# Macaron block: denominators by token and head, ELU over two engines, a later range check and a new order

### What does this kernel compute?

```python
x = x + 0.5 * ffn(layernorm(x))      # ffn: down(silu(gate(x)) * up(x)), 256 -> 768 -> 256
x = x + attention(layernorm(x))
x = x + 0.5 * ffn(layernorm(x))

# attention, 16 heads of 16
q_prime = elu(q) + 1.0
k_prime = elu(k) + 1.0
context = q_prime . cumsum(k_prime outer v)
norm = (q_prime * cumsum(k_prime)).sum(d)       # one number per token and head
output = context / (norm + 1e-6)
return output @ out_w + out_b
```

### What was edited?

- Denominators: the product is turned round, so that z is the stationary operand and one column per head the moving one. The result has tokens on partitions and 64 numbers (4 chunks x 16 heads) per half. VectorE adds epsilon and inverts these 64; ScalarE spreads each over the 16 columns of its head; TensorE transposes the result, and ScalarE copies it to where the old inverses stood.
- ELU + 1 is max(exp(min(x, 0)), x + 1) in both. Before: ScalarE x + 1, VectorE the minimum, ScalarE the exponential, VectorE the maximum. After: ScalarE relu(-x), x + 1 and exp(-relu(-x)), VectorE the maximum.
- GpSimd writes only two constants ahead of its program; the others, and the zeros of the value tiles, come behind the first transposes.
- The maxima of the weights, the comparison and the decision move from the first FFN to the end of the last.
- The first gate product of a half takes both high parts first and waits for the low part of its input only in between.
- The step lists of TensorE, VectorE, ScalarE and GpSimd are in a new order, with other PSUM banks.

```diff
@@ GpSimd
+            def rest_of_constants():
+                pool.wait_ge(xt_done, 2)
+                nc.gpsimd.memset(minus_half[:, :], -0.5).then_inc(pool_consts_ready, 1)
...
+                for h in range(2):
+                    for t in range(T):
+                        nc.gpsimd.memset(v_tok[:, h, t], 0.0).then_inc(v_zeroed, 1)
@@ ScalarE
-            def x_plus_one(split, b, h, j):
+            def elu_parts(split, b, h, j):
...
+                nc.scalar.activation(elu_e[:, j % 2, :], src, ACT.Relu, bias=minus_bqk[:, j:j + 1],
+                                     scale=-c_att).then_inc(relu_done, 1)
+                nc.scalar.activation(elu_r[:, j % 2, :], src, ACT.Identity, bias=bqk1[:, j:j + 1],
+                                     scale=c_att).then_inc(lin_done, 1)
+                act.wait_ge(relu_done, b * N_PROJ + (4 * h + j + 1))
+                nc.scalar.activation(elu_e[:, j % 2, :], elu_e[:, j % 2, :], ACT.Exp, scale=-1.0).then_inc(elu_done, 1)
...
-                nc.scalar.activation(den[:, f, :], ps[:, DEN_BANK[h][f], :], ACT.Identity,
-                                     bias=den_eps[:, 0:1]).then_inc(den_copied, 1)
+            def spread_inverse(b, h):
+                act.wait_ge(inverse_done, b * 2 + (h + 1))
+                nc.scalar.activation(inverse_rows.rearrange("p t (h d) -> p (t h) d", d=D),
+                                     inverse[:, :, :].rearrange("p t h -> p (t h)").unsqueeze(2).broadcast_to([P, T * H, D]),
+                                     ACT.Copy).then_inc(inverse_spread, 1)
+            def copy_rden(b, h, i):
...
+                nc.scalar.activation(rden[:, 2 * i:2 * i + 2].rearrange("p t f q -> p (t f q)"),
+                                     ps[:, RT_BANK[h][i], :], ACT.Copy).then_inc(rden_ready, 1)
@@ ScalarE, the order in the first FFN
                 silu_of(b, 1)
-                hi_of_h(split, b, 0)
-                if split:
-                    hi_of_w(wqkv, wqkv16, w_qkv_loaded)
                 silu_of(b, 2)
                 hi_of_h(split, b, 1)
-                if split:
-                    hi_of_w(wo, wo16, w_out_loaded)
                 silu_of(b, 3)
                 hi_of_h(split, b, 2)
-                hi_of_h(split, b, 3)
                 silu_of(b, 4)
                 copy_xt(split, b, 2, 0)
+                hi_of_h(split, b, 3)
+                if split:
+                    hi_of_w(wqkv, wqkv16, w_qkv_loaded)
@@ VectorE
-                nc.vector.tensor_scalar(elu_e[:, j % 2, :], elu_r[:, j % 2, :], 1.0, None, ALU.min).then_inc(min_done, 1)
...
-                nc.vector.reciprocal(rden[:, :, tok], den[:, :, tok]).then_inc(rden_ready, 1)
+                nc.vector.tensor_scalar(den[:, :], ps[:, DEN_BANK[h], 0:T * H], DEN_EPS, None, ALU.add).then_inc(den_taken, 1)
+                own(den_taken, b * 2 + (h + 1))
+                nc.vector.reciprocal(inverse[:, :, :].rearrange("p t h -> p (t h)"), den[:, :]).then_inc(inverse_done, 1)
@@ VectorE, the order in the first FFN
                 gate_times_up(split, b, 1)
                 if split:
-                    lo_of_w(0, wqkv, wqkv16)
+                    biases()
                 gate_times_up(split, b, 2)
                 ln_apply(b, 2, 0)
+                ln_apply(b, 2, 1)
                 gate_times_up(split, b, 3)
-                ln_apply(b, 2, 1)
-                if split:
-                    biases()
-                    lo_of_w(1, wo, wo16)
-                if split:
-                    largest_down()
                 lo_of_xt(split, b, 2, 0)
                 gate_times_up(split, b, 4)
+                if split:
+                    lo_of_w(0, wqkv, wqkv16)
@@ VectorE, the order in the last FFN
                 gate_times_up(split, b, 17)
+                if split:
+                    largest_gate_up(0)
                 lo_of_h(split, b, 17)
                 gate_times_up(split, b, 18)
+                if split:
+                    largest_gate_up(1)
+                gate_times_up(split, b, 19)
                 residual(split, b, 2, 0)
+                if split:
+                    largest_down()
...
+                if split:
+                    largest_out()
                 lo_of_h(split, b, 22)
+                if split:
+                    compare_with_limits()
                 gate_times_up(split, b, 23)
+                if split:
+                    decide()
@@ TensorE
-                    return [(w16[:, part, k, cols], xT16[:, h, k, r, :]) for k in range(KE) for r in (HI, LO)]
+                    return [(w16[:, part, k, cols], xT16[:, h, k, r, :]) for r in (HI, LO) for k in range(KE)]
...
+                    if split and m == 0 and i == KE:
+                        pe.wait_ge(xt_lo_done, count)
...
-                nc.tensor.matmul(ps[:, DEN_BANK[h][f], :], same_head[:, :], z[:, f, :],
-                                 start=True, stop=True).then_inc(den_done, 1)
+                for t in range(T):
+                    for f in range(KE):
+                        at = t * H + f * (H // 2)
+                        last = nc.tensor.matmul(ps[:, DEN_BANK[h], at:at + H // 2], z[:, f, t * P:t * P + P],
+                                                same_head[:, 0:P:D], start=(t == 0 and f == 0), stop=True,
+                                                skip_group_check=True)
...
+            def transpose_inverse(b, h, i):
+                pe.wait_ge(inverse_spread, b * 2 + (h + 1))
+                for t in (2 * i, 2 * i + 1):
+                    for f in range(KE):
+                        col = (t % 2) * E + f * P
+                        last = nc.tensor.transpose(ps[:, RT_BANK[h][i], col:col + P],
+                                                   inverse_rows[:, t, f * P:f * P + P], ident[:, :])
```

More of the change, by code:

```diff
@@ L41 @@
 RSQRT_MAGIC = float(0x5F3759DF)
[L44 to L56, removed]
+XT_BANK = ((0, 1), (6, 7), (7, 4), (6, 4), (4, 0), (2, 0))
+GATE_BANK = (2, 4, 6, 0, 4, 0, 1, 5, 7, 1, 5, 1, 7, 4, 2, 5, 4, 5, 4, 0, 5, 4, 0, 3)
+UP_BANK = (3, 5, 7, 1, 5, 4, 6, 0, 4, 6, 0, 5, 6, 0, 1, 7, 1, 7, 2, 1, 7, 2, 4, 6)
+DOWN_BANK = ((2, 3), (2, 3), (3, 6), (1, 5))
+QK_BANK = ((6, 7, 0, 4), (5, 4, 7, 5))
+V_BANK = ((1, 5), (0, 0))
+KT_BANK = ((7, 6), (3, 4))
+RT_BANK = ((7, 2), (4, 7))
+OUT_BANK = ((2, 5), (5, 3))
+ST_BANK = (7, 3)
+DEN_BANK = (5, 4)
+SC_BANK = ((0, 1, 2, 3), (0, 1, 2, 3), (0, 1, 2, 3), (0, 1, 2, 3), (2, 3, 6, 7), (0, 1, 6, 7), (0, 1, 6, 7), (0,
+    1, 5, 6))
+NUM_BANK = (6, 4, 1, 5, 2, 3, 2, 1)
 CHECK_BANK = 7
@@ L163, in build @@
         state = sb("state", [P, N_CH - 1, KE, 2, D])
-        den = sb("den", [P, KE, HALF])
-        rden = sb("rden", [P, KE, HALF])
+        den = sb("den", [P, T * H])
+        inverse = sb("inverse", [P, T, H])
+        rden = sb("rden", [P, T, KE, P])
         oT = sb("oT", [P, KE, HALF])
@@ L315, in _ @@
             nc.gpsimd.memset(zeros16[:, :], 0.0).then_inc(zeros_ready, 1)
[L316 to L327, removed]
+            nc.gpsimd.memset(zero[:, :], 0.0).then_inc(zeros_ready, 1)
+            def rest_of_constants():
+                pool.wait_ge(xt_done, 2)
+                nc.gpsimd.memset(minus_half[:, :], -0.5).then_inc(pool_consts_ready, 1)
+                nc.gpsimd.memset(needed[:, 0:NL], P - 0.5)
+                nc.gpsimd.memset(needed[:, NL:2 * NL], 0.5)
+                for i, (most, fewest) in enumerate(LIMITS):
+                    nc.gpsimd.memset(upper[:, i:i + 1], most)
+                    nc.gpsimd.memset(lower[:, i:i + 1], fewest).then_inc(pool_consts_ready, 1)
+                for h in range(2):
+                    for t in range(T):
+                        nc.gpsimd.memset(v_tok[:, h, t], 0.0).then_inc(v_zeroed, 1)
             def pow_rstd(b, at):
+                pool.wait_ge(pool_consts_ready, 1)
                 pool.wait_ge(var_ready, b * N_LN + at)
@@ L583, in program @@
+                elu_parts(split, b, 0, 1)
                 even_q(b, 0, 0)
[L584 to L587, removed]
+                elu_parts(split, b, 0, 2)
                 even_q(b, 0, 1)
-                x_plus_one(split, b, 0, 3)
-                exp_of_min(b, 0, 3)
+                elu_parts(split, b, 0, 3)
+                copy_xt(split, b, 4, 0)
                 copy_high(b, 0)
@@ L602, in program @@
-                exp_of_min(b, 1, 0)
+                elu_parts(split, b, 1, 3)
+                load_table(ACT.Silu)
+                even_q(b, 1, 1)
+                even_q(b, 1, 0)
+                copy_rden(b, 0, 0)
+                copy_rden(b, 0, 1)
+                copy_k(b, 1, 0)
                 hi_of_o(split, b, 0)
-                x_plus_one(split, b, 1, 1)
                 hi_of_o(split, b, 1)
-                exp_of_min(b, 1, 1)
-                even_q(b, 1, 0)
-                x_plus_one(split, b, 1, 2)
@@ L622, in program @@
+                copy_high(b, 6)
+                copy_rden(b, 1, 0)
+                copy_high(b, 7)
+                hi_of_o(split, b, 4)
```

(111 more changed lines are left out.)

442 lines of the change are left out of this document (182 added, 260 removed).

### What did one profiled run look like?

One profiled execution on the slowest core, in us unless ns is written; L12 is line 12 of the kernel. 1 busy time (PEld: TensorE's weight loads), 2 busy tenths in 40 slices (PEclk: granted clock), 3 DMA queues, 4 the chain that ended last, 5 costly groups with the idle time before them and its releaser, 6 DMA issues.

```text
span 158.2 us, 3232 instructions; the slowest of 8 cores (154.7 to 158.2 us)
## 1 busy us (share of the span) xinstructions
PE 134.4 (85%) x1250; PEld 80.8 (51%) x1250; DVE 124.9 (79%) x243; ACT 72.8 (46%) x118; POOL 75.2 (47%) x81
## 2 busy tenths in 40 slices
PE   6985992799999899895799898778999989999920
PEld 2333450476545367653556466346556756646510
DVE  7989965998897439999999999999995686633350
ACT  3136408534355597173435696524444236453400
POOL 8300053702258623388786557986847252245000
PEclk9999999579999999999999999999999999999985
DMA  4989480000000000000000000000000000040012
GB/s 136 192 259 268 62 266 14 4 0 0 0 0 0 6 2 0 0 4 0 4 2 4 0 0 4 0 4 0 4 0 0 4 0 0 2 135 0 0 65 82
DMA packets 4819, 6.02 MB, mean 38 GB/s; under 512 B 448, under 2 KB 3776, under 8 KB 4800
## 3 DMA queue, kind: packets, MB, share of 16 engines
q1 hardware_dynamic: 4800, 5.77, 13.4%
HBM read 4.72 MB, written 1.05 MB: 36 GB/s over the span
## 4 chain that ended last, share of the span: by engine, by line
PE 40%; DVE 29%; issue 9%; DMA 9%; SPq 5%; ACT 3%; POOL 1%; DVEq 0%; POOLq 0%
PE ps L1107 24%; DMA wqkv<-w_qkv 9%; PE ps L1164 7%; DVE xn L750 7%; DVE scores L826 3%; DVE h L770 3%; PE ps L1257 3%; DVE stats L695 3%; PE ps L1128 2%; SPq L284 2%; DVE xr L786 2%; DVE kcum L818 2%; DVE kT L799 2%; PE ps L1251 2%; PE ps L1233 1%
## 5 line engine op out<-in xcount | busy, mean ns | idle before, releaser
L358 POOL TENSOR_TENSOR hT<-h,hT 128x512 f16<-128x512 f32 x19 | 22.6, 1189 | 41.0 <-ACT hT L483 40.7
L1164 PE MATMUL ps<-wd,hT 128*128 128x256 f16 x192 | 25.8, 279 | 1.4 <-DVE hT L779 1.4
L1107 PE MATMUL ps<-xT,wu 128*128 128x512 f16 x96 | 25.6, 390 | 0.0
L1107 PE MATMUL ps<-xT,wg 128*128 128x512 f16 x96 | 24.7, 379 | 0.8 <-issue 0.8
L770 DVE SCALAR_TENSOR_TENSOR h<-ps,silu 128x512 f32<-128x512 f32 x24 | 16.4, 686 | 11.0 <-PE ps L1107 5.9
L483 ACT ACTIVATE hT<-h 128x512 f16<-128x512 f32 x24 | 15.1, 628 | 21.5 <-DVE h L770 21.5
L1164 PEld LDWEIGHTS ps<-wd,hT 128*128 128x128 f16 x192 | 19.1, 100 | 8.6 <-DVE hT L779 1.6
L476 ACT ACTIVATE silu<-ps 128x512 f32<-128x512 f32 x24 | 14.2, 591 | 14.9 <-PE ps L1107 14.8
L364 POOL TENSOR_TENSOR scores<-scores,causal 128x1024 f32<-128x1024 f32 x8 | 19.8, 2474 | 2.5 <-ACT scores L526 2.5
L1128 PE MATMUL ps<-ident,xn 128*128 128x128 f32 x48 | 8.3, 304 | 8.3 <-DVE xn L750 8.2
L1107 PEld LDWEIGHTS ps<-xT,wg 128*128 128x128 f16 x96 | 9.3, 98 | 10.0 <-issue 1.6
(11 more groups left out here) (103 smaller groups left out, 213.6 us busy)
## 6 DMA issues: line engine op xcount, KB each, us to landing
xr<-x SPq DMA_DIRECT2D x4, 256.0 KB, 6.9
out<-xr SPq DMA_DIRECT2D x4, 256.0 KB, 3.3
wg<-w_gate SPq DMA_DIRECT2D x3, 256.0 KB, 6.8
wu<-w_up SPq DMA_DIRECT2D x3, 256.0 KB, 7.0
wd<-w_down SPq DMA_DIRECT2D x1, 768.0 KB, 11.1
wqkv<-w_qkv SPq DMA_DIRECT2D x1, 768.0 KB, 13.8
wo<-w_out SPq DMA_DIRECT2D x1, 256.0 KB, 14.0
bv<-b_v SPq DMA_DIRECT2D x1, 128.0 KB, 10.2
```

The source lines that it names most:

```text
L358: nc.gpsimd.tensor_tensor(hT16[:, s // KF, s % KF, 1, :], h32[:, n % 2, :], hT16[:, s // KF, s % KF, 0, :], ALU.subtract).then_inc(h_lo_do ...
L1107: last = nc.tensor.matmul(dst, stationary, moving, start=(i == 0), stop=(i == len(terms) - 1))
L1164: last = nc.tensor.matmul(dst, part, (wd16 if split else wd)[:, k, :], start=(k == 0 and r == 0 and t % 2 == 0), stop=(k == KF - 1), skip_ ...
```

### How fast was the old version?

| | |
|---|---|
| median of 3 runs | 159.66 us (159.15 to 160.44) |
| the profiled execution | 160.47 us, span of its slowest core 158.2 us |
| PE busy | 134.4 us (85%) |
| DVE busy | 124.9 us (79%) |
| ACT busy | 72.8 us (46%) |
| POOL busy | 75.2 us (47%) |
| spans of the cores | 154.7 to 158.2 us |

### Did it help?

Change in run time: -4.3%.

The changed kernel takes 152.72 us in the median of 4 runs (152.4 to 153.33), against 159.59 us of the kernel before (4 runs): a ratio of 0.957, with a 95% interval of 0.952 to 0.962. The profiled execution took 152.4 us and its slowest core spans 150.6 us (158.2 before).

What follows compares the result with a forecast made beforehand. It took TensorE's stop in the first FFN and VectorE's load in the attention as the limits: 159.7 - 5 - 4.5 + 0.5 - 1 = 149.7 us; predicted 149.5, range 145 to 154.5.

Steps and rivals of the forecast that it cites:

- the attention stage: Attention, 66 to 114 us: at most 8 us to gain, counted as 4.5 for the longer inverse chain and scores waiting for masks.
- The last stretch: After the attention: the range check adds some 7.6 us to VectorE, and later h tiles lose 0.5 us.
- The first FFN, forecast at 5 us and 1 us for the start: Idle time and clock return at most 6.4 us, counted as 5; memsets and maxima leaving the first products' way give 1.
- the stop of TensorE: First FFN, 24 to 28 us: TensorE busy 0.63 of 4 us; at most 3.4 us of idle time come back.
- the low clock behind the stop: First FFN, the 8 us after 28 us: granted 0.63 of full speed; at most 3.0 us come back.
- the start gains from memsets moved off: Ahead of the first products: memsets and maxima no longer stand in front, 1 us gained for both.
- 13.8 us off it: Attention: cheaper reciprocals (12.2 us before) and minima leaving (2.9 us) take some 13.8 us off VectorE.
- so TensorE becomes the limit there at nearly 40 us, a gain of at most 8: Attention: with VectorE relieved from 47.7 busy us of 48, TensorE sets the stage's length.
- the term for TensorE: Attention: TensorE loses 4.5 us of wide denominator products and gains about 3 us of transposes and small products.
- something that would eat "part" of the gain: Attention: scores still waiting for masks, with the longer inverse chain, reduce the gain of at most 8 us to 4.5.
- The way to slower: Inverse chain bare, some 3 us per half, and checks delaying h tiles by 7.6 us: 163.3 us; slower by over 1%, chance 0.04.

### Why the time came out near the forecast, and which steps failed

The forecast was 149.5 us, in a range of 145 to 154.5, and the kernel took 152.7 instead of 159.6. The direction and the size of the gain ahead of the attention were right, and the attention stage was wrong: it was forecast to gain 4.5 us and lost 0.8. The last stretch came out 1.9 us better than forecast and hid a part of that, so that the time is only 3.2 us off is in part luck.

**The main cause.** Of the 6.9 us gained, 6.3 lie ahead of the attention: 2.7 up to the first gate product and 3.6 from there to the first score, which comes at 57.6 us instead of 64.1. There VectorE was led through work and waits that nothing needed yet: 7.6 us of maxima for the range check, and the split of the attention weights, for which it stood 3.1 us behind a transfer. With the maxima alone put back into the first FFN the kernel took 158.8 us, which is 6.1 of the 6.9 us; the stretch from the first gate product to the first score grew from 44.7 to 49.9 us, some 3.5 us of it by the work and the rest by a lower clock. With the split alone put back it grew to 49 or 50 us, also in part by the clock, and TensorE stood 4.2 us for the second layernorm. The two costs don't add up: together they would exceed what was gained, and with either alone the stretch is longer than in the kernel before, which has both and took 48.3 us. So each is enough to lose the 3.6 us of this stretch. Neither touches the 2.7 us of the start, of which the runs show a cause for 0.5 alone.

**The first FFN, forecast at 5 us and 1 us for the start.** Measured: 3.6 us between first gate product and first score, and 2.7 us at the start, 6.3 in all. The size is right, its shares are not. The forecast named one source for the stop of TensorE, the split that waits for its transfer; the run with the maxima put back shows that they weigh as much. It counted up to 3.0 us for the low clock behind the stop, read on the slowest core, where this stretch took 50.4 us. There the granted clock fell to 1.2 GHz, its lower level, for 6.8 us. On six cores such a dip was half as long and the stretch took 47.6 to 48.5 us, and the one core without took 47.5, so in the median the clock was worth 0.8 us. That the start gains from memsets moved off was only half a reason: with GpSimd's constants back in front of its program the first gate product came at 13.6 us instead of 13.1, with the zeros alone moved behind the first transposes in the kernel before it came at 15.4 us instead of 15.8, and with the maxima put back it came at 13.1 still. What is left for the other 2 us is the order of the first steps, where the layernorm is now applied ahead of a weight conversion that waits for its transfer, and the gate product that starts on the high parts alone. That part was argued from the timeline and not run.

**The attention, forecast to gain 4.5 us.** It gained nothing: 54.7 us against 58.2 - 4.3 = 53.9 once the five gate and up products that moved behind it are taken out, and 53.1 against 52.8 us on cores without a dip of the clock in it (there the four transposes that moved ahead of it, 0.6 us, are taken out too). The forecast took VectorE for the engine that held this stage, because it was busy in 47.7 of 48 us, and took 13.8 us off it. The step that failed is "so TensorE becomes the limit there at nearly 40 us, a gain of at most 8", and three things stand in its place.

First, the term for TensorE had the wrong sign. 4.5 us were to leave and about 3 to come; 6.5 came. The turned denominators have 8 columns to move, but they load a 128x128 float32 block 32 times instead of 8, and a load took 191 ns: 3.9 us, hardly less than the 4.5 of the wide product. The transposes of the inverses took 2.6 us. The fp16 loads of the same shape in this kernel take 98 ns. The Trainium skill, page "TensorE: Matmul & The Clock Gate", section "Weight-path perf modes — Fast Weight Load (FWL) and DoubleRow", says that the fast weight load is on for full 128-column weights unless they are float32, and the trace agrees, 191 against 98 ns.

Second, a part of the time taken from VectorE came back as longer operations beside GpSimd. In the changed kernel two pairs of applications of the layernorm took 2.77 and 3.01 us, and a pair took 0.73 us where GpSimd was idle. The timeline of core 1, VectorE:

```profile
57.48 0.73 DVE L764 TENSOR_SCALAR xn<-xr,mean,rstd 128x256 f32<-128x256 f32 x2
61.55 2.60 DVE L827 TENSOR_TENSOR_SCAN kcum<-ones,kT 128x512 f32<-128x512 f32 x1
...
96.89 2.77 DVE L764 TENSOR_SCALAR xn<-xr,mean,rstd 128x256 f32<-128x256 f32 x2
99.92 3.01 DVE L764 TENSOR_SCALAR xn<-xr,mean,rstd 128x256 f32<-128x256 f32 x2
```

and GpSimd's masks on the same core:

```profile
60.69 2.39 POOL L374 TENSOR_TENSOR scores<-scores,causal 128x1024 f32<-128x1024 f32 x1
...
96.83 2.36 POOL L374 TENSOR_TENSOR scores<-scores,causal 128x1024 f32<-128x1024 f32 x1
99.70 2.40 POOL L374 TENSOR_TENSOR scores<-scores,causal 128x1024 f32<-128x1024 f32 x1 [0.52 <-ACT scores L546]
```

Each slow pair begins with a mask and ends behind it: its first application alone took 2.45 and 2.33 us instead of 0.40. The scan at 61.55 took 2.60 us, and 1.21 us in the kernel before where it met no mask. TensorE's last transposes of this layernorm waited 2.1 us at 104 us for VectorE's mask, which stood behind these. The Trainium skill, page "SBUF — State Buffer", section "SBUF: two separate sides", says that VectorE and GpSimd share a pair of ports by an exclusive lock that is held for a whole instruction, against VectorE operations in a two-port mode or with two SBUF inputs. By that rule a scan, which has two SBUF inputs, ends behind the mask that it meets, and so does an application if it ran in a two-port mode, which the trace doesn't say. The trace agrees: the scan ended at 64.15 us and its mask at 63.08, and the first applications of the two pairs ended at 99.34 and 102.25 us, 0.15 us behind their masks.

Third, what held the stage was GpSimd's masks, of 2.4 to 3.3 us each, with the waits around them. With the masks cut to a quarter of their columns the attention took 47.3 us, TensorE was busy 46.75 of them, and the kernel took 145.3 us. The prediction named masks as something that would eat "part" of the gain; with the masks at full width none was left. Whether the mask's own length or its hold on VectorE is the larger share was not parted by a run. The waits point to the hold: of the 5.6 us that TensorE was idle in this stage on core 1, it waited 4.7 for VectorE, 0.3 for a product by GpSimd, and none for a mask by GpSimd. TensorE's own work there is 47.5 us over a stage of 53.1, so even with no wait left at most 5.6 us could come off.

Nor did VectorE's load alone hold the kernel before, although it was busy in 47.7 of 48 us. With its eight reciprocals replaced by operations that took 6.5 us instead of 13.9, VectorE was busy 4.0 us less and the attention fell by 0.5 us (1.0 with the clock). In the new order its load counts for more: 13.9 us of reciprocals added there cost 6.9 us (159.6 us), a part of it in clock. So the small inverse saves about 7 us against the new order without it, and the new order spends about as much. Which of its steps do that stays open.

**The rest, forecast to lose 0.5 us.** It gained 1.4 us. TensorE was idle 2.0 of 28.4 us there in the kernel before and 0.3 of 31.3 in the changed one. VectorE was busy 26.6 of 32.5 us with the maxima, and they cost nothing: with the maxima taken out of this stretch and put back into the first FFN it took 31.3 us just the same.

**The way to slower.** The forecast priced a bare inverse chain and delayed h tiles at 163.3 us. Neither came: the last stretch took 31.3 us with the maxima and without, and on core 1 the trace names no step of the inverse chain among TensorE's waits in the attention, which lost 0.8 us and not 6.

### What carries over to other kernels?

Work that nothing needs yet, checks and conversions of later weights above all, belongs behind the layernorm that feeds the next products, on an in-order engine that is nearly full; here moving one of the two pieces back cost as much as both had gained in that stretch. A share of 99% on one engine is not proof that it leads: replace its costliest operation by a cheap one of the same size and look whether the stage shrinks (here 0.5 us for 4.0 us less of VectorE), before a redesign is priced on it. Look also at what its operations stand behind: here VectorE's stood behind GpSimd's masks, and masks of a quarter of the width took the stage from 54.7 to 47.3 us. Before a float32 product is turned round so that few columns move, count its weight loads.

### What did the runs show of the hardware that was not expected?

- Float32 products of a 128x128 stationary block with 8 columns, 16 matmul instructions for 8 products, took 1.92 us, 120 ns for each instruction. Over both halves TensorE was busy 3.9 us with them, and 3.7 us with loading their weights.
- A reciprocal of 256 columns took 1.74 us and one of 64 columns 0.55 us; a multiplication of 256 columns with both inputs in SBUF took 0.41 to 0.43 us in five of eight cases and 0.9 to 2.6 us in the other three, 0.82 us in the mean.
- Three 32x32 operations on VectorE took 3.2 us (the first of them 2.84) beside two memsets of 1.8 us each on GpSimd, 1.2 us beside eight memsets of a quarter of the size, and 0.55 us beside none.
- The granted clock fell inside the attention of the changed kernel, on core 6 twice: it was 0.57 of full speed in the mean from 72 to 76 us, behind 8 us with TensorE busy in 6.1, and 0.82 and 0.75 from 104 to 108 and 108 to 112 us, behind 8 us with 5.2 busy (98 to 106). Core 1 had no such dip and took 53.1 us for the stage, the cores with one took 54.6 to 54.8, core 6 took 56.6: each cost 1.5 to 2 us. With narrow masks, where TensorE was busy 46.75 of 47.3 us, no core had one there.
